# Grouped, partition-major input transfers at the start of an eight-core graph-attention kernel

## The chip, the cores and the metric
The kernel runs on the 8 cores of one Trainium2 chip. Each core computes 2 of the 16 batch items and never talks to another core. The metric is the device time, in microseconds, of the slowest core.

## The reference, cut to what matters
```python
# x (16, 512, 384), adj (16, 512, 512), weights (384, 384), all float32; 12 heads of 32
q = (x @ Wq.T).reshape(B, N, 12, 32)
k = (x @ Wk.T).reshape(B, N, 12, 32)
v = (x @ Wv.T + bv).reshape(B, N, 12, 32)
a = einsum('bnhd,bmhd->bhnm', q, k) * 384**-0.5 + adj[:, None]
a = where(all(a == 0, axis=-1)[..., None], -inf, a)     # rows with nothing in them
a = nan_to_num(softmax(a, axis=-1))
o = einsum('bhnm,bmhd->bnhd', a, v).reshape(B, N, 384)
return layernorm(x + o @ Wo.T + bo)
```

## The kernel before, in words
The 384 features lie as three tiles of 128 partitions. Matrix products of x and the weights are made in three parts, high by high, high by low and low by high: each operand is rounded into a "high" tile (ScalarE, `w_high_part` line 778 and `x_high_part` line 783, the latter for the left 256 columns; VectorE rounds the right 256 in `x_other_half`, line 890) and the rest goes into a "low" tile (VectorE, `x_low_part` line 894 and `w_low_part` line 884; GpSimd, line 427, for the weight pieces from the fifth on).

The weights come as eight pieces, named in `W_PIECES` (line 76) by matrix and columns: K0, Q0, K1, Q1, V, K2, Q2, O. K0 and Q0 make the keys and queries of head group 0. A group is four heads, and a batch item has three groups. A group has 16 units, each a head by a tile of 128 query rows; `unit` (line 136) gives their order. In the first eight units of the whole program the heads run inside, so units 0 to 3 use rows 0 to 127 and units 4 to 7 rows 128 to 255 of the adjacency; afterwards the row tile runs inside.

Each engine has an order written out by hand. TensorE starts with nine warm-up products on zeros (`keep_warm`, line 554). Then comes `first_pair` (line 572): three products of x tile 0 with K0, two warm-up products, three of x tile 0 with Q0, and twelve that use x tiles 1 and 2 with K0 and Q0 in turn. K1 follows, then four small products, then `burst(0)` (line 640), which makes the scores of units 0 to 3. ScalarE's order at the start (lines 840 to 854) is: x tile 0, K0, Q0, x tile 1, x tile 2, K1, then the first read of a finished product, key group 0 (line 803), then Q1, query group 0 (line 809), V, key group 1, and the exponentials. VectorE's (lines 1028 to 1048) is: half and low part of x tile 0, low parts of K0 and Q0, x tiles 1 and 2, low part of K1, low parts of the keys and queries, and the row maxima `row_max` (line 875), which wait for the adjacency.

All transfers are issued by the one queue of SyncE (lines 373 to 409). At the start these are x tile 0, K0, Q0, x tiles 1 and 2, K1, Q1, adjacency tile 0, V, adjacency tile 1, the bias of V, K2 and Q2. Then the queue waits for both parts of group 0's keys and queries and issues twelve `stack` copies (line 355) with adjacency tiles 2 and 3 between the sixth and the seventh. A semaphore for a transfer counts 16, and only the full count lets a reader go. Until they are rounded, the raw weights lie in memory that is later used for the turned probabilities (`pt`, slot 1) and for the residual. The raw x tiles have a tile of their own, `x_cols`. For the second batch item the x tiles are loaded into `x_cols` again, each behind a wait on the low parts of the first.

Of the kernel before, what the change touches and what calls it, by code (L numbers as in the profile page):

```python
# [16 lines left out]
F32 = mybir.dt.float32  # L17
# [11 lines left out]
P = 128  # L29
# [48 lines left out]
W_BY_VECTOR = 4  # L78
V_PIECE, O_PIECE = 4, 7


# [105 lines left out]

def build(nc, x_t, x, adj, w0, w1, w2, w3, w4, w5, w6, w7, bv, bo, out):
    weights = (w0, w1, w2, w3, w4, w5, w6, w7)
    with ExitStack() as ctx:  # L190
# [35 lines left out]


        w_early = pt[:, 1].rearrange("p a m n -> p (a m n)")
        w_late = resid[:, 0].rearrange("p t d -> p (t d)")

        def w_raw(i):

            width = [G * (cols.stop - cols.start) for _, cols in W_PIECES]
            if W_PIECES[i][0] == O:
                flat = w_late[:, 0:width[i]]
            else:
                first = sum(width[:i])
                flat = w_early[:, first:first + width[i]]
            return flat.rearrange("p (t o) -> p t o", t=G)

# [13 lines left out]

        w_loaded = [sem(f"w_loaded{i}") for i in range(len(W_PIECES))]
        bv_loaded, bo_loaded, resid_loaded = sem("bv_loaded"), sem("bo_loaded"), sem("resid_loaded")
        x_loaded = [sem(f"x_loaded{t}") for t in range(G)]
        adj_loaded = [sem(f"adj_loaded{t}") for t in range(NT)]
        stack_loaded = [[sem(f"stack_loaded{g}_{a}") for a in range(A)] for g in range(G)]
# [65 lines left out]
        @block.sync  # L325
        def _(sp):
            def load_w(i):
                src = weights[i]
                sp.dma_start(w_raw(i), src).then_inc(w_loaded[i], 16)

            def load_x(b, t):
                if b:

                    sp.wait_ge(x_lo_by_vector, t + 1)
                sp.dma_start(x_cols[:, t, :], x_t[b, t * P:(t + 1) * P, :]).then_inc(x_loaded[t], 16)

            def load_adj(b, t):
                sp.dma_start(adj_rows[:, t, :], adj[b, t * P:(t + 1) * P, :]).then_inc(adj_loaded[t], 16)

            def load_adj_half(b, half):  # L340

                sp.wait_ge(max_done, UNITS * b - UNITS_H * (HALVES - 1 - half))
                for n2 in range(PER_HALF):
                    load_adj(b, half * PER_HALF + n2)
# [24 lines left out]
            def store(b, t):  # L369
                sp.wait_ge(y_ready, NT * b + t + 1)  # L370
                sp.dma_start(out[b, t * P:(t + 1) * P, :], resid[:, b, t, :]).then_inc(stored, 16)

            load_x(0, 0)
            load_w(0)
            load_w(1)
            load_x(0, 1)
            load_x(0, 2)
            load_w(2)
            load_w(3)
            load_adj(0, 0)  # L380
            load_w(4)
            load_adj(0, 1)
            load_bias(bv_rows, bv, bv_loaded)
            load_w(5)
            load_w(6)

            def load_other_half():

                for t in range(PER_HALF, NT):
                    load_adj(0, t)  # L390

            stack(0, 0, load_other_half)
            load_w(7)
            load_bias(bo_rows, bo, bo_loaded)
            stack(0, 1)
            for t in range(G):
                load_x(1, t)
            load_resid(0)
            stack(0, 2)
            stack(1, 0, lambda: load_adj_half(1, 0))  # L400
            load_resid(1)
            load_adj_half(1, 1)
            stack(1, 1)
            stack(1, 2)
            for b in range(B):
                for t in range(NT):
                    store(b, t)

            sp.wait_ge(stored, 16 * NT * B)

        @block.gpsimd
        def _(pool):
# [20 lines left out]
            def x_parts(t):  # L433

                pool.wait_ge(x_loaded[t], 16 * B)
# [438 lines left out]
        def _(dve):  # L874
            def row_max(u):
                b, g, half, a, n2, t = unit(u)

                dve.wait_ge(adj_loaded[t], 16 * (b + 1))
                wait(dve, turned, u + 1 - SLOTS)
# [10 lines left out]
            def x_other_half(t):  # L890
                dve.wait_ge(x_loaded[t], 16)
                nc.vector.tensor_copy(xt_hi[:, t, HN:N], x_cols[:, t, HN:N]).then_inc(x_hi_by_vector, 1)

            def x_low_part(t):
                dve.wait_ge(x_hi_ready, t + 1)
                dve.wait_ge(x_hi_by_vector, t + 1)
                nc.vector.tensor_tensor(xt_lo[:, t, :], x_cols[:, t, :], xt_hi[:, t, :].bitcast(F32), ALU.subtract).then_inc(x_lo_by_vector, 1)

# [217 lines left out]
```

## Time and profile before
| | us |
|---|---|
| median of 3 runs | 162.51 |
| lowest and highest run | 161.71, 163.33 |
| the profiled execution, its own time | 161.65 |
| its span, the slowest core (core 2) | 159.8 |
| shortest span (core 7) | 159.1 |
| TensorE busy on core 2 | 151.8 (95%) |
| VectorE, ScalarE, GpSimd busy | 128.4, 121.0, 51.6 |

The span runs from the first to the last instruction of a core, and 1.85 us of the profiled execution lie outside it. TensorE is busy nearly throughout. In the page's strip of 40 slices, 4 us each, its first digit is 7, its second 6, and from the third on it reads 9 up to the third from the end.

### The profile page before, as it was taken

The numbers are of one execution on the slowest core, as the hardware profiler recorded it, in microseconds if no ns is written. First come the engines' busy times: TensorE is split into PE (matmuls) and PEld (weight loads), VectorE is DVE, ScalarE is ACT, GpSimd is POOL, SyncE is SP. The second block draws the span as 40 slices with busy tenths as digits, with TensorE's granted clock in tenths as the row PEclk, the third lists the DMA queues.
The fourth block names the chain that finished last, engine by engine and source line by source line (L and its number), as shares of the span: only waits on it lengthen the run. The fifth ranks groups of instructions, "written<-read, shape, count | busy, mean of one in ns | idle before, by whom it ended". The sixth has DMA issues, their size and how long they took to land.

```text
span 159.8 us, 3480 instructions; the slowest of 8 cores (159.1 to 159.8 us)
## 1 busy us (share of the span) xinstructions
PE 151.8 (95%) x1031; PEld 113.3 (71%) x1031; DVE 128.4 (80%) x332; ACT 121.0 (76%) x293; POOL 51.6 (32%) x92
## 2 busy tenths in 40 slices
PE   7699999999999999999999999999999999999960
PEld 2287879888558888548885869966598846868750
DVE  0466969988989997558798749998799996998793
ACT  3348679898678999949989968986969967896200
POOL 2002405008895682000412004750004880372212
PEclk9999999999999999999999999999999999999997
DMA  4996999995699008296247900007810111001022
GB/s 140 196 296 211 183 252 260 250 206 152 189 201 201 4 0 184 49 242 166 92 139 180 202 10 0 4 2 164 197 32 4 51 49 53 0 2 49 4 98 98
DMA packets 10674, 19.23 MB, mean 120 GB/s; under 512 B 1696, under 2 KB 4768, under 8 KB 10656
## 3 DMA queue, kind: packets, MB, share of 16 engines
q1 hardware_dynamic: 10656, 19.01, 46.8%
q8 instruction: 9, 0.15, 0.4%
q14 instruction: 9, 0.07, 0.2%
HBM read 8.00 MB, written 1.57 MB: 60 GB/s over the span
## 4 chain that ended last, share of the span: by engine, by line
PE 90%; DMA 3%; ACT 2%; DVE 1%; issue 1%; SPq 1%; POOLq 0%; POOL 0%; ACTq 0%
PE turn_bank L668 29%; PE chunk_bank L537 24%; PE o_bank L688 14%; PE score_bank L657 13%; DMA pt<-w 3%; PE score_bank L537 3%; PE chunk_bank L630 2%; PE turn_bank L569 1%; PE score_bank L637 1%; PE chunk_bank L592 1%; PE chunk_bank L569 1%; PE chunk_bank L602 1%; ACT w_hi L781 1%; POOLq L190 0%; DVE kq_parts L908 0%
## 5 line engine op out<-in xcount | busy, mean ns | idle before, releaser
L789 ACT ACTIVATE p_rows<-p_rows,neg_max 128x512 f32<-128x512 f32 x96 | 68.7, 717 | 8.4 <-DVE neg_max L881 8.0
L881 DVE CUSTOM_DVE_ANT_0 p_rows<-score_bank,adj_rows 128x512 f32<-128x512 f32 x94 | 62.6, 682 | 3.1 <-PE score_bank L657 1.8
L668 PEld LDWEIGHTS turn_bank<-ident,p_rows 128*128 128x128 f32 x384 | 45.4, 141 | 20.0 <-ACT p_rows L789 10.2
L668 PE MATMUL turn_bank<-ident,p_rows 128*128 128x128 f32 x384 | 58.8, 276 | 0.0
L837 ACT ACTIVATE pt<-turn_bank 128x512 f32<-128x512 f32 x52 | 30.7, 591 | 10.4 <-PE turn_bank L668 9.4
L657 PE MATMUL score_bank<-kq_stack 96*128 96x512 f32 x88 | 38.3, 435 | 0.0
L1025 DVE COPY pt<-turn_bank 128x512 f32<-128x512 f32 x44 | 30.2, 686 | 6.9 <-PE turn_bank L668 6.5
L688 PE MATMUL o_bank<-pt,v_rows 128*32 128x512 f32 (+1 forms) x224 | 23.5, 537 | 0.0
L789 ACT ACTIVATION_READ_ACCUMULATOR p_rows<-p_rows,neg_max 128x1 f32 x96 | 18.2, 190 | 0.0
L657 PEld LDWEIGHTS score_bank<-kq_stack 96*128 96x128 f32 x88 | 16.6, 189 | 0.9
L480 POOL TENSOR_TENSOR ot_lo<-o_cols,ot_hi 128x512 fp32r<-128x512 f32 x3 | 3.9, 1295 | 31.6 <-ACT ot_hi L828 31.6
L537 PE MATMUL chunk_bank<-xt_hi,w_hi 128*128 128x512 f32 x30 | 13.7, 455 | 0.0
L688 PEld LDWEIGHTS o_bank<-pt,v_rows 128*32 128x32 f32 x224 | 5.8, 109 | 9.7 <-issue 8.8
L537 PE MATMUL chunk_bank<-xt_hi,w_lo 128*128 128x512 f32 x30 | 11.8, 394 | 0.0
L537 PE MATMUL chunk_bank<-xt_lo,w_hi 128*128 128x512 f32 x30 | 11.7, 392 | 0.0
L480 POOL TENSOR_TENSOR xt_lo<-o_cols,xt_hi 128x512 fp32r<-128x512 f32 (+1 forms) x3 | 3.3, 1103 | 24.5 <-ACT xt_hi L828 24.5
L430 POOL TENSOR_TENSOR w_lo<-pt,w_hi 128x384 fp32r<-128x384 f32 (+1 forms) x3 | 4.7, 1571 | 20.0 <-ACT w_hi L781 20.0
L537 PE MATMUL chunk_bank<-w_hi,xt_hi 128*128 128x384 f32 x24 | 9.9, 413 | 0.0
L537 PE MATMUL chunk_bank<-w_lo,xt_hi 128*128 128x384 f32 x24 | 8.1, 338 | 0.0
L537 PE MATMUL chunk_bank<-w_hi,xt_lo 128*128 128x384 f32 x24 | 8.1, 337 | 0.0
L903 DVE TENSOR_TENSOR kq_parts<-chunk_bank,kq_parts 128x512 fp32r<-128x512 f32 x6 | 4.1, 690 | 4.8 <-ACT kq_parts L803 4.7
L881 DVE DVE_READ_ACCUMULATOR2_ANT neg_max<- 128x1 f32 x96 | 8.0, 83 | 0.0
(113 smaller groups left out, 211.6 us busy)
## 6 DMA issues: line engine op xcount, KB each, us to landing
kq_stack<-kq_parts SPq DMA_DIRECT2D x72, 128.0 KB, 2.5
adj_rows<-adj SPq DMA_DIRECT2D x8, 256.0 KB, 4.7
x_cols<-x_t SPq DMA_DIRECT2D x6, 256.0 KB, 4.4
resid<-x SPq DMA_DIRECT2D x2, 768.0 KB, 5.8
out<-resid SPq DMA_DIRECT2D x8, 192.0 KB, 1.9
pt<-w SPq DMA_DIRECT2D x6, 192.0 KB, 6.9
pt<-w SPq DMA_DIRECT2D x1, 576.0 KB, 9.1
resid<-w SPq DMA_DIRECT2D x1, 576.0 KB, 5.6
```

Of the source, the lines that this page charges most:

```text
L430: nc.gpsimd.tensor_tensor(w_lo[:, w, :, cols], w_raw(i), w_hi[:, w, :, cols].bitcast(F32), ALU.subtract).then_inc(w_lo_by_pool, 1)
L480: nc.gpsimd.tensor_tensor(lo[:, g, cols], o_cols[:, cols], hi[:, g, cols].bitcast(F32), ALU.subtract).then_inc(o_lo_ready, 1)
L537: last = pe.matmul(dst, left[i][:, t, left_cols], right[j][:, t, right_cols], start=(t == 0 and i == j), stop=(t == G - 1 and i == 1))
L569: return pe.matmul(bank[:, :], weight(w)[part][:, t, 0:P], x_part[:, t, :], start=(t == 0 and part == 0 and x_part is xt_hi), stop=(t == G ...
L657: pe.matmul(bank_of(u)[:, :], q_stack[:, slot, a, rows], k_stack[:, slot, a, :], start=True, stop=True).then_inc(scores_done, 1)
L668: last = pe.transpose(turn_bank[u % TURN_BANKS][:, m * P:(m + 1) * P], p_rows[:, u % SLOTS, m * P:(m + 1) * P], ident[:, :])
L688: last = pe.matmul(o_bank[a * HD:(a + 1) * HD, sum_cols(i)], v_rows[:, m, head:head + HD], keys, start=(m == 0), stop=(m == NT - 1), tile_ ...
L789: nc.scalar.activation(p_rows[:, u % SLOTS, :], p_rows[:, u % SLOTS, :], ACT.Exp, bias=neg_max[:, column(u):column(u) + 1], scale=-1.0, ac ...
L837: nc.scalar.activation(pt[:, h % PT_SLOTS, a, :, n2 * P:(n2 + 1) * P], turn_bank[u % TURN_BANKS][:, :].rearrange("p (m n) -> p m n", m=NT) ...
L881: nc.vector.tensor_tensor_reduce(p_rows[:, u % SLOTS, :], bank_of(u)[:, :], adj_rows[:, t, :], -1.0, BIG, ALU.add, ALU.min, neg_max[:, col ...
L903: nc.vector.tensor_tensor(kt_lo[:, slot, :], bank[:, :], kt_hi[:, slot, :].bitcast(F32), ALU.subtract).then_inc(kq_lo_ready, 1)
L1025: nc.vector.tensor_copy(pt[:, h % PT_SLOTS, a, :, n2 * P:(n2 + 1) * P], turn_bank[u % TURN_BANKS][:, :].rearrange("p (m n) -> p m n", m=NT ...
```

## The change
The host lays several inputs out by partition, so that what one transfer brings lies in one stretch for each partition. One transfer, `first`, brings x tile 0, K0 and Q0 (640 KB); a second, `x_others`, brings x tiles 1 and 2 (512 KB). Then come K1 with Q1 (384 KB), V, both adjacency tiles of the first half in one (512 KB), the bias of V, and K2 with Q2. V now stands before the adjacency. The thirteen transfers ahead of the first `stack` become seven. The other half of the adjacency is one transfer, where it was two, between the same stack copies; so are the halves of the second batch item. The raw x tiles of the first batch item lie in slot 2 of `pt`, so that the x loads of the second batch item have no wait of their own. The readers wait for the grouped transfers' semaphores. No instruction of the compute engines is added, removed or moved.

```diff
+W_TRANSFERS = [(0, 1), (2, 3), (4,), (5, 6), (7,)]
+FIRST_W = len(W_TRANSFERS[0]) * G * P
...
+        w_first = pt[:, 2].rearrange("p a m n -> p (a m n)")
...
+        def x_first(t):
+            first_col = 0 if t == 0 else FIRST_W + t * N
+            return w_first[:, first_col:first_col + N]
...
+            def load_x(t):
+                sp.dma_start(x_cols[:, t, :], x_t[t * P:(t + 1) * P, :]).then_inc(x_loaded[t], 16)
+            def load_adj(b, half):
+                tiles = slice(half * PER_HALF, (half + 1) * PER_HALF)
+                wait(sp, max_done, UNITS * b - UNITS_H * (HALVES - 1 - half) if b else 0)
+                sp.dma_start(adj_rows[:, tiles, :], adj[b, :, tiles, :]).then_inc(adj_loaded[half], 16)
...
-            load_x(0, 0)
-            load_w(0)
+            sp.dma_start(w_first[:, 0:N + FIRST_W], first).then_inc(w_loaded[0], 16)
+            sp.dma_start(w_first[:, N + FIRST_W:G * N + FIRST_W], x_others).then_inc(x_others_loaded, 16)
             load_w(1)
-            load_x(0, 1)
-            load_x(0, 2)
             load_w(2)
+            load_adj(0, 0)
+            load_bias(bv_rows, bv, bv_loaded)
             load_w(3)
-            load_adj(0, 0)
+            stack(0, 0, lambda: load_adj(0, 1))
             load_w(4)
-            load_adj(0, 1)
-            load_bias(bv_rows, bv, bv_loaded)
-            load_w(5)
-            load_w(6)
...
-                act.wait_ge(w_loaded[i], 16)
+                act.wait_ge(w_loaded[transfer_of(i)], 16)
...
-                act.wait_ge(x_loaded[t], 16)
-                nc.scalar.activation(xt_hi[:, t, 0:HN], x_cols[:, t, 0:HN], ACT.Copy).then_inc(x_hi_ready, 1)
+                act.wait_ge(x_others_loaded if t else w_loaded[0], 16)
+                nc.scalar.activation(xt_hi[:, t, 0:HN], x_first(t)[:, 0:HN], ACT.Copy).then_inc(x_hi_ready, 1)
...
-                dve.wait_ge(adj_loaded[t], 16 * (b + 1))
+                dve.wait_ge(adj_loaded[half], 16 * (b + 1))
```
In the new code `load_w(n)` loads transfer n of `W_TRANSFERS`.

## Rows read from the trace of the kernel before

**Rows 1.** Spans and mean granted TensorE clock of three of the cores.
```profile
core 2: 159.8 us, clock 0.994
core 5: 159.5 us, clock 0.998
core 7: 159.1 us, clock 0.989
```
**Rows 2.** The page, chain that ended last on core 2, shares of the span.
```profile
PE 90%; DMA 3%; ACT 2%; DVE 1%; issue 1%; SPq 1%; POOLq 0%; POOL 0%; ACTq 0%
```
**Rows 3.** The chain in order of time, core 2: start us, us, what.
```profile
1.63 5.50 DMA pt<-w
...
8.89 0.23 PE chunk_bank L569
...
11.51 0.70 ACT kq_parts L803 x2
```
**Rows 4.** Timeline, core 2: start, us, engine, line, work [idle before <-releaser].
```profile
0.73 0.39 SPq L335 DMA_DIRECT2D x_cols<-x_t  x1
3.89 0.42 ACT L785 ACTIVATE xt_hi<-x_cols 128x256 fp32r<-128x256 f32 x1 [1.89 <-DMA x_cols<-x_t]
4.94 0.47 PE L569 MATMUL chunk_bank<-xt_hi,w_hi 128*128 128x512 f32 x1
5.96 0.60 PE L556 MATMUL o_bank<-warm 128*128 128x512 bf16 x2
7.82 0.47 PE L569 MATMUL turn_bank<-xt_hi,w_hi 128*128 128x512 f32 x1 [1.25 <-ACT w_hi L781]
8.70 0.42 ACT L785 ACTIVATE xt_hi<-x_cols 128x256 fp32r<-128x256 f32 x1 [0.35 <-DMA x_cols<-x_t]
9.77 0.53 ACT L781 ACTIVATE w_hi<-pt 128x384 fp32r<-128x384 f32 x1 [0.65 <-DMA pt<-w]
```
**Rows 5.** Timeline of core 5, where Q0 landed earliest.
```profile
4.58 1.01 ACT L781 ACTIVATE w_hi<-pt 128x384 fp32r<-128x384 f32 x2 [0.35 <-DMA pt<-w]
5.25 0.51 PE L569 MATMUL chunk_bank<-xt_hi,w_hi 128*128 128x512 f32 x1
7.05 0.40 PE L569 MATMUL turn_bank<-xt_hi,w_lo 128*128 128x512 f32 x1
7.87 0.42 ACT L785 ACTIVATE xt_hi<-x_cols 128x256 fp32r<-128x256 f32 x1 [2.27 <-DMA x_cols<-x_t]
8.33 0.50 PE L569 MATMUL chunk_bank<-xt_hi,w_hi 128*128 128x512 f32 x1 [0.88 <-ACT xt_hi L785]
11.21 0.60 ACT L803 ACTIVATE kq_parts<-chunk_bank 128x512 fp32r<-128x512 f32 x1 [1.44 <-PE chunk_bank L569]
```
**Rows 6.** Timeline of core 0, rounding of Q0 and of x tile 2.
```profile
6.11 0.52 ACT L781 ACTIVATE w_hi<-pt 128x384 fp32r<-128x384 f32 x1 [1.07 <-DMA pt<-w]
9.24 0.42 ACT L785 ACTIVATE xt_hi<-x_cols 128x256 fp32r<-128x256 f32 x1 [0.90 <-DMA x_cols<-x_t]
```
**Rows 7.** Timeline of core 7, first read of key group 0.
```profile
10.73 0.60 ACT L803 ACTIVATE kq_parts<-chunk_bank 128x512 fp32r<-128x512 f32 x1 [1.03 <-PE chunk_bank L569]
```
**Rows 8.** Stretches of core 0: length, busy us of the engines, PEclk, DMA share, GB/s.
```profile
2.00:4.00 2.00, 2.00 (x6) 0.76 (x5) 0.22 (x1) 0.22 (x2) 0.10 (x1) 1.00 0.97 305
...
4.50:5.50 1.00, 1.00 (x3) 0.35 (x2) 0.86 (x2) 0.52 (x1) 0.00 (x0) 1.00 0.00 0
```
**Rows 9.** Core 2: Q1, issued near 3.5, and adjacency tile 1, issued 4.95; last column us to landing.
```profile
pt<-w SPq DMA_DIRECT2D x1, 192.0 KB, 7.1
adj_rows<-adj SPq DMA_DIRECT2D x1, 256.0 KB, 9.3
```
**Rows 10.** Timeline of core 2, the first row maximum.
```profile
15.31 0.69 DVE L881 CUSTOM_DVE_ANT_0 p_rows<-score_bank,adj_rows 128x512 f32<-128x512 f32 x1 [0.70 <-PE o_bank L637]
```
**Rows 11.** The waits of the SyncE queue on core 2 up to 40 us, the longest.
```profile
SPq L364 <- DVE kq_parts L908: 6.2, 1, 6.2
```
**Rows 12.** Timeline of core 2, the warm-up products.
```profile
1.18 3.69 PE L556 MATMUL o_bank<-warm 128*128 128x512 bf16 x9 [1.18 <-DVE warm L1028]
```

More of the change, by code:

```diff
@@ L185, in wait, with build @@
         engine.wait_ge(semaphore, count)
-def build(nc, x_t, x, adj, w0, w1, w2, w3, w4, w5, w6, w7, bv, bo, out):
-    weights = (w0, w1, w2, w3, w4, w5, w6, w7)
+def build(nc, first, x_others, k1_q1, v, k2_q2, o, x_t, x, adj, bv, bo, out):
+    weights = (first, k1_q1, v, k2_q2, o)
     with ExitStack() as ctx:
@@ L225, in build, with width, transfer_of, w_flat @@
         neg_mean, rstd, minus_half = sb("neg_mean", [P, NT, 1]), sb("rstd", [P, NT, 1]), sb("minus_half", [P, 1])
+        w_first = pt[:, 2].rearrange("p a m n -> p (a m n)")
         w_early = pt[:, 1].rearrange("p a m n -> p (a m n)")
         w_late = resid[:, 0].rearrange("p t d -> p (t d)")
-        def w_raw(i):
[L233 to L239, printed above, removed]
+        def width(i):
+            _, cols = W_PIECES[i]
+            return G * (cols.stop - cols.start)
+        def transfer_of(i):
+            return next(n for n, pieces in enumerate(W_TRANSFERS) if i in pieces)
+        def w_flat(pieces):
+            total = sum(width(i) for i in pieces)
+            if O_PIECE in pieces:
+                return w_late[:, 0:total]
+            if 0 in pieces:
+                return w_first[:, N:N + total]
+            first_col = sum(width(i) for i in range(len(W_TRANSFERS[0]), pieces[0]))
+            return w_early[:, first_col:first_col + total]
+        def w_raw(i):
+            pieces = W_TRANSFERS[transfer_of(i)]
+            first_col = sum(width(k) for k in pieces if k < i)
+            return w_flat(pieces)[:, first_col:first_col + width(i)].rearrange("p (t o) -> p t o", t=G)
+        def x_first(t):
+            first_col = 0 if t == 0 else FIRST_W + t * N
+            return w_first[:, first_col:first_col + N]
         kt_hi, kt_lo, qt_hi, qt_lo = (kq_parts[:, :, part] for part in (K_HI, K_LO, Q_HI, Q_LO))
@@ L253, in build @@
         last_bank = [chunk_bank[0]] + score_bank
-        w_loaded = [sem(f"w_loaded{i}") for i in range(len(W_PIECES))]
+        w_loaded = [sem(f"w_loaded{i}") for i in range(len(W_TRANSFERS))]
         bv_loaded, bo_loaded, resid_loaded = sem("bv_loaded"), sem("bo_loaded"), sem("resid_loaded")
-        x_loaded = [sem(f"x_loaded{t}") for t in range(G)]
-        adj_loaded = [sem(f"adj_loaded{t}") for t in range(NT)]
+        x_others_loaded, x_loaded = sem("x_others_loaded"), [sem(f"x_loaded{t}") for t in range(G)]
+        adj_loaded = [sem(f"adj_loaded{half}") for half in range(HALVES)]
         stack_loaded = [[sem(f"stack_loaded{g}_{a}") for a in range(A)] for g in range(G)]
@@ L326, in _, with load_w @@
         def _(sp):
[L327 to L344, printed above, removed]
+            def load_w(n):
+                sp.dma_start(w_flat(W_TRANSFERS[n]), weights[n]).then_inc(w_loaded[n], 16)
+            def load_x(t):
[4 more added lines that the diff above has]
+                sp.dma_start(adj_rows[:, tiles, :], adj[b, :, tiles, :]).then_inc(adj_loaded[half], 16)
             def load_bias(rows, src, loaded):
@@ L371, in store @@
                 sp.dma_start(out[b, t * P:(t + 1) * P, :], resid[:, b, t, :]).then_inc(stored, 16)
-            load_x(0, 0)
-            load_w(0)
+            sp.dma_start(w_first[:, 0:N + FIRST_W], first).then_inc(w_loaded[0], 16)
+            sp.dma_start(w_first[:, N + FIRST_W:G * N + FIRST_W], x_others).then_inc(x_others_loaded, 16)
             load_w(1)
-            load_x(0, 1)
-            load_x(0, 2)
             load_w(2)
+            load_adj(0, 0)
+            load_bias(bv_rows, bv, bv_loaded)
             load_w(3)
-            load_adj(0, 0)
+            stack(0, 0, lambda: load_adj(0, 1))
             load_w(4)
-            load_adj(0, 1)
-            load_bias(bv_rows, bv, bv_loaded)
-            load_w(5)
-            load_w(6)
[L387 to L393, printed above, removed]
             load_bias(bo_rows, bo, bo_loaded)
@@ L396, in _ @@
             for t in range(G):
-                load_x(1, t)
+                load_x(t)
             load_resid(0)
             stack(0, 2)
-            stack(1, 0, lambda: load_adj_half(1, 0))
+            stack(1, 0, lambda: load_adj(1, 0))
             load_resid(1)
-            load_adj_half(1, 1)
+            load_adj(1, 1)
             stack(1, 1)
@@ L433, in x_parts @@
             def x_parts(t):
-                pool.wait_ge(x_loaded[t], 16 * B)
+                pool.wait_ge(x_loaded[t], 16)
                 pool.wait_ge(kq_done, 2 * G)
@@ L890, in x_other_half @@
             def x_other_half(t):
-                dve.wait_ge(x_loaded[t], 16)
-                nc.vector.tensor_copy(xt_hi[:, t, HN:N], x_cols[:, t, HN:N]).then_inc(x_hi_by_vector, 1)
+                dve.wait_ge(x_others_loaded if t else w_loaded[0], 16)
+                nc.vector.tensor_copy(xt_hi[:, t, HN:N], x_first(t)[:, HN:N]).then_inc(x_hi_by_vector, 1)
             def x_low_part(t):
@@ L896, in x_low_part @@
                 dve.wait_ge(x_hi_by_vector, t + 1)
-                nc.vector.tensor_tensor(xt_lo[:, t, :], x_cols[:, t, :], xt_hi[:, t, :].bitcast(F32), ALU.subtract).then_inc(x_lo_by_vector, 1)
+                nc.vector.tensor_tensor(xt_lo[:, t, :], x_first(t), xt_hi[:, t, :].bitcast(F32), ALU.subtract).then_inc(x_lo_by_vector, 1)
             def chunk(kind, index, b, bank):
@@ L1104 @@
     matrices = (L0_gnn_Wk, L0_gnn_Wq, L0_gnn_Wv, L0_gnn_Wo)
-    shared = {f"w{i}": rows(matrices[w], cols) for i, (w, cols) in enumerate(W_PIECES)}
-    shared |= {"bv": L0_gnn_bv, "bo": L0_gnn_bo}
-    split = {"x_t": x.transpose(0, 2, 1), "x": x, "adj": adj}
+    flat = [rows(matrices[w], cols).reshape(P, -1) for w, cols in W_PIECES]
+    k0_q0, k1_q1, v, k2_q2, o = (np.concatenate([flat[i] for i in pieces], axis=1) for pieces in W_TRANSFERS)
+    shared = {"k1_q1": k1_q1, "v": v, "k2_q2": k2_q2, "o": o, "bv": L0_gnn_bv, "bo": L0_gnn_bo}
     shared = {name: np.ascontiguousarray(a) for name, a in shared.items()}
-    own = [shared | {name: np.ascontiguousarray(a[c * B:(c + 1) * B]) for name, a in split.items()} for c in range(CORES)]
+    x_cols = x.transpose(0, 2, 1)
+    adj_rows = adj.reshape(BATCHES, NT, P, N).transpose(0, 2, 1, 3)
+    own = []
+    for c in range(CORES):
+        mine = slice(c * B, (c + 1) * B)
+        x_0, *others = x_cols[c * B].reshape(G, P, N)
+        split = {"first": np.concatenate([x_0, k0_q0], axis=1), "x_others": np.concatenate(others, axis=1),
+                 "x_t": x_cols[c * B + 1], "x": x[mine], "adj": adj_rows[mine]}
+        own.append(shared | {name: np.ascontiguousarray(a) for name, a in split.items()})
     args = {name: nc.dram_tensor(name, a.shape, mybir.dt.from_np(a.dtype), kind="ExternalInput").ap() for name, a in own[0].items()}
```

## The prediction, made before the changed kernel ran
> **What bounds the kernel now.** I read the spans first, because the slowest of eight cores is the time. They lie within 0.7 us, and the granted clock is near full on all [rows 1]. The page's chain is next: 90% of it is TensorE and 3% is transfers [rows 2]. In order of time, the chain of core 2 has its one transfer near the start, 5.50 us of waiting for a weight piece issued at about 1.6; it lands at 7.13 and is Q0 [rows 3]. From there the chain runs through the first products to ScalarE's first read of key group 0 at 11.51, and no transfer stands in it again. So only what moves that read, which I call R, can move the end. The cores say that it does so one to one: R is 11.51, 11.21 and 10.73 on cores 2, 5 and 7 [rows 3, 5, 7], their spans are 159.8, 159.5 and 159.1 [rows 1], and the difference is 148.3, 148.3 and 148.4. The sum is therefore made for R on the slowest core and added to the profiled execution's 161.65 (span 159.8 and 1.85 around it). The median of the runs, 162.51, is 0.86 above that, and I carry the difference over to it.
>
> **What waits for what, part by part.** R needs three things, and I price each by its new transfer.
>
> First, `first` must have landed (call its time F), with x tile 0, K0 and Q0 in it. Before, these came one by one, and the pieces covered each other. On core 2 x tile 0 was there at 3.89, the first product ran at 4.94, all three for K0 and two warm-up products were done at 6.56, and TensorE then stood idle for 1.25 us until Q0 was rounded [rows 4]. With one semaphore that work waits for the last byte of Q0. Rounding x tile 0 and K0 up to the first product takes 4.94 - 3.89 = 1.05 us [rows 4]. The products of x tile 0 with both pieces, warm-up included, can be read where Q0 came early, on core 5: 7.05 - 5.25 plus one step of 0.23 is 2.03 us [rows 3, 5]. The twelve other products and the step to ScalarE take 11.21 - 8.33 = 2.88 us [rows 5]. Together R cannot be before F + 5.96. Break-even with 11.51 needs F at 5.55.
>
> When does F come? It holds just the bytes of the old x tile 0, K0 and Q0, in the same place of the queue, so its nearest rows are the landings of Q0, at most 5.1 on core 5 (both pieces are rounded in one stretch of 1.01 from 4.58), 6.11 on core 0 and 7.13 on core 2 [rows 3, 5, 6]. From below, F is bounded by what 16 engines give: after a start near 2.0, 655 KB at the 305 GB/s of core 0 [rows 8] take 2.1 us, and adding half a us until a reader sees it gives 4.7. From above it is 7.13. I take 6.1, the middle row: the slowest core counts, which speaks for later, and there are a third as many rows to fetch and two fewer semaphores ahead of it, which speaks for earlier. R is then 12.06.
>
> Second, `x_others` (landing at X). From the rounding of x tile 1 to R core 5 takes 11.21 - 7.87 = 3.34 us, with x tile 2's work hidden in it, though that came 0.8 us later [rows 5]. Now both tiles come together, so R is at least X + 3.34. Its bytes end where x tile 2's ended, which was rounded at 8.70 on core 2 and at 9.24 on core 0 [rows 4, 6]. It is the second transfer issued, where x tile 2 was the fifth, and an issue takes 0.39 us [rows 4]. That matters where the engines ran dry: on core 0 they moved nothing from 4.50 to 5.50 [rows 8]. From below, 1.18 MB from 2.0 on at those 305 GB/s [rows 8] and half a us give X = 6.4, from above it is 9.24; I take 8.5, near core 2's row, where no such hole was seen. R is at least 11.84, less than the 12.06 from `first`.
>
> Third, K1 with Q1 (at Z). ScalarE rounds K1 ahead of R, 0.53 us [rows 4], so R is at least Z + 0.53. Q1 was issued near 3.5 and landed 7.1 later, at 10.6 [rows 9], and the pair ends with the same bytes: R at least 11.1. This does not bind, but it caps any gain at about 0.4 us unless the whole stream comes faster.
>
> So R goes from 11.51 to 12.06, and the cost is 0.55 us. Its ends are F = 4.7 (then Z, X or F itself holds R near 10.7 to 11.1) and F = 7.13 (R = 13.1, a cost of 1.6).
>
> The rest costs nothing, and this is its cover. Seven issues instead of thirteen free the SyncE queue sooner, but it then waits for the low part of the queries, 6.2 us before [rows 11]. V comes 256 KB earlier. The first adjacency half now ends with what used to be adjacency tile 1, issued at 4.95 and landed 9.3 later, at 14.25 [rows 9]; the first row maximum is at 15.31 [rows 10], so 1.06 us cover it. If that cover were gone, units 0 to 3, ScalarE's exponentials and TensorE's first transposes would wait for it; if R is later, the cover grows. The bias of V and K2 with Q2 still precede the stacks and are used long after. The other adjacency half saves one issue between the stack copies, which nothing in the chain waits for [rows 2]. The waits of the second item's x loads were long met, so dropping them moves nothing. The slot borrowed for raw x is first written by unit 16's probabilities.
>
> A rule speaks for more gain than I allow. Core 2 shows x tile 0, issued at 0.73, ready at 3.89, about 3.1 us for 256 KB [rows 4]. The Trainium skill, "DMA: Bandwidth & Descriptors", section "Anatomy of one DMA", puts the cost at a fixed 2.0 us plus the bytes at 436 GB/s, and its section "Rules for kernel authors" says to coalesce small transfers into large ones. By that estimate F is 4.2 and R about 10.2. The measured landings of the same bytes do not follow it.
>
> **Rivals.**
> *The hole closes.* The engines of core 0 moved nothing for a us while x tile 1 was due by the queue's order [rows 8]. If this came from many small transfers standing in the queue, larger and earlier ones flow through. Then every core looks like core 5: F about 4.9, R = 10.86, with Z and X earlier too. That is -0.65 us, 161.9. For it speaks core 5 with its early Q0 [rows 5]; against it, core 2 waited for Q0 longest though its three pieces were issued before any of this [rows 3].
>
> *TensorE's clock falls in the longer gap.* This is the one that ends clearly slower. The nine warm-up products took 3.69 us, 0.41 each, against 0.23 a product later [rows 3, 12]: the first is the pace of 1.2 GHz for 512 columns, the second that of 2.4 GHz, though the granted clock reads 1.00 [rows 8]. They end at 4.87. The next product is now at F + 1.05, a gap of 2.3 us at my F; the gap of 1.25 us before did no harm [rows 4]. It decides if a gap over 1.25 us costs the fast pace. Six products and two warm-up ones then take 8 x 0.41 = 3.3 us instead of 2.03, and some of the other twelve cost 0.18 more each: 1.3 to 3.4 us on top of 0.55. At the lower end, which I take, 164.4; at the upper 166.5. No row shows so long a gap with the pace after it.
> The Trainium skill, "TensorE: Matmul & The Clock Gate", section "Part 1: The HAM clock gate", says that the gate sets half or full rate by how busy the engine was of late.
>
> *Nothing changes.* If F is near 5.6 and X near 8.2, R stays at 11.5 and the time at 162.5. The bytes and their order are the same, which speaks for it.
>
> *The adjacency half binds.* It would have to land after 15.4, over 1 us later than its last tile did; the price is that lateness, some 0.5 us: 163.0 or more.
>
> **How the numbers follow.** My forecast, x tile 0's work made serial behind `first`, costs 0.55: 163.1, chance 0.49, its own range 162.4 to 164.1. The closed hole at 161.9 has 0.19, no change at 162.5 has 0.14, the clock at 164.4 has 0.14, the adjacency half 0.04. About 1%, 1.6 us, is what a measurement of this kernel can tell from no change. The forecast lies inside it except for its upper end (0.06 of its chance) and the clock rival outside it by most of its chance (0.11); with some for the adjacency half and for the scatter of the runs (161.71 to 163.33), slower by over 1% gets 0.21. Faster by over 1% needs the closed hole and more than its price: 0.07. The rest, 0.72, is within 1%. The range must take in the closed hole with the scatter, 161.4, and the clock rival, 164.5.
>
> **What would show it.** Right: the first rounding of x tile 0 at about 6.1 on the slowest core, where it was at 3.89 on core 2; no idle time of TensorE between K0's and Q0's products but a gap of over 2 us ahead of them; R near 12.1; spans still R + 148.3. The closed hole: first rounding below 5.3. The clock: first products over 0.4 us apart after the gap. The adjacency half: a VectorE wait on adj_rows near 15. Wrong altogether: spans that no longer follow R, so a wait further on.

## The result and the profile after

The changed kernel takes 165.39 us, the median of 4 runs from 164.72 to 165.58. The kernel before took 162.22 beside it. The ratio is 1.0167, with a 95% interval of 1.0117 to 1.0217: slower by 1.7%. The ratios, here and below, use only fast executions, in which neither half of the chip ran at a lower clock, while the medians take in all (a few of e6, e10 and e11 were slow), so the two need not agree (the medians here give 1.0195). The forecast was 163.1 and its range ended at 164.5, so the sign was right and the size was not.

The profiled execution took 164.72 us with a span of 162.9. Its cores no longer have spans within 0.7 us, as they had in the kernel before [rows 1]. Spans and mean granted clocks:

```profile
core 0: 159.9 us, clock 0.998
core 1: 162.9 us, clock 0.987
core 2: 160.2 us, clock 0.998
core 3: 162.8 us, clock 0.988
core 4: 161.9 us, clock 0.987
core 5: 162.6 us, clock 0.989
core 6: 161.5 us, clock 0.996
core 7: 159.4 us, clock 0.995
```

Three cores are near where all stood before (159.1 to 159.8); five lie 1.9 to 3.3 us above 159.6. The chain in order of time on the slowest one, core 1, shows what happened to them. It answers to [rows 3]; columns are start, length and what:

```profile
0.73 6.34 DMA pt<-first
...
7.09 0.42 ACT xt_hi L791
...
8.06 1.55 PE chunk_bank L575 x3
9.61 0.88 PE o_bank L562 x2
10.49 1.28 PE turn_bank L575 x3
...
12.17 0.23 PE turn_bank L575
...
14.57 0.69 ACT kq_parts L809 x2
```

Two things are to be seen. The first transfer stands in the chain for 6.34 us, and nothing can begin before it has landed. And the products after it take 0.43 us each or more (1.55 for three, 0.88 for two, 1.28 for three), while those from 12.17 on take 0.23. R, ScalarE's first read of key group 0, comes at 14.57 where it was at 11.51 on the slowest core, 3.06 us later; the profiled times, 164.72 and 161.65, differ by 3.07.

Stretches of core 3 and, below them, of core 2 give the clock. The columns are those of [rows 8]: stretch and length, busy us of TensorE, its weight loads, VectorE, ScalarE and GpSimd, granted clock, DMA share, GB/s.

```profile
5.20:8.60 3.40, 0.54 (x2) 0.34 (x2) 1.36 (x3) 1.34 (x4) 0.00 (x0) 1.00 0.92 240
8.60:12.00 3.40, 3.40 (x9) 2.16 (x10) 2.83 (x7) 1.15 (x3) 0.00 (x0) 0.50 1.06 333
...
5.20:8.60 3.40, 2.89 (x11) 2.09 (x12) 2.81 (x6) 1.61 (x5) 0.00 (x0) 1.00 0.96 249
8.60:12.00 3.40, 3.40 (x16) 2.82 (x15) 1.73 (x3) 1.69 (x5) 0.00 (x0) 1.00 0.98 181
```

Core 3 was busy for only 0.54 of 3.4 us, and in the next stretch the granted clock reads 0.50, that is 1.2 GHz: 9 products where core 2 makes 16. The timeline of core 3 has the gap in brackets:

```profile
8.06 0.47 PE L575 MATMUL chunk_bank<-xt_hi,w_hi 128*128 128x512 f32 x1 [2.86 <-ACT w_hi L787]
...
14.58 0.60 ACT L809 ACTIVATE kq_parts<-chunk_bank 128x512 fp32r<-128x512 f32 x1 [4.29 <-PE chunk_bank L575]
```

The trace records the fall on cores 1, 3, 4 and 5. Core 6 is another kind: its granted clock reads 1.00 throughout, yet its products start 0.43 us apart until 9.9 and 0.23 us apart from then on. Before a first recorded change the column reads 1.00 at either pace (the nine warm-up products took 4.02 us on core 6, 0.45 each, beside 1.00), so the pace of the products has to be read beside it. Two of its products:

```profile
7.53 0.63 PE L575 MATMUL chunk_bank<-xt_lo,w_hi 128*128 128x512 f32 x1
7.96 0.63 PE L575 MATMUL chunk_bank<-xt_hi,w_lo 128*128 128x512 f32 x1
```

Set side by side, for the eight cores (F is the first rounding of x tile 0, X that of x tile 1, R as in the prediction, all in us):

| core | F | X | R | R - F | span - R | clock |
|---|---|---|---|---|---|---|
| 0 | 4.87 | 6.61 | 10.87 | 6.00 | 149.0 | full |
| 1 | 7.09 | 9.20 | 14.57 | 7.48 | 148.3 | half 8.6 to 12.0 |
| 2 | 4.74 | 7.18 | 10.71 | 5.97 | 149.5 | full |
| 3 | 7.09 | 8.50 | 14.58 | 7.49 | 148.2 | half 8.6 to 12.0 |
| 4 | 6.27 | 7.93 | 13.57 | 7.30 | 148.3 | half 7.4 to 10.8 |
| 5 | 6.70 | 9.03 | 14.30 | 7.60 | 148.3 | half 8.8 to 12.3 |
| 6 | 6.00 | 8.38 | 13.04 | 7.04 | 148.5 | half pace until 9.9 |
| 7 | 5.15 | 7.72 | 11.15 | 6.00 | 148.3 | full |

At full clock R - F is 6.0, the 5.96 of the sum. On core 1 the loss can be split by the prediction's own terms: of the 3.06 us, 0.55 were forecast, 0.99 are F at 7.09 instead of 6.1, and 1.52 are R - F at 7.48 instead of 5.96.

F lies between 4.74 and 7.09. Cores 0 and 1 split into an early one (4.87) and a late one (7.09), so do cores 2 and 3 (4.74 and 7.09); cores 6 and 7 do so less. In another run of the same kernel the spans were 162.8, 160.7, 163.4, 160.0, 163.3, 159.5, 159.1 and 162.3: in every pair one is late again, but not always the same one. A third had 159.5 and 160.3 on cores 0 and 1, so a pair need not have a late core.

On the early cores 0 and 2 something else appears: their spans are R + 149.0 and R + 149.5 instead of 148.3. The timeline of core 2:

```profile
14.76 1.17 ACT L787 ACTIVATE w_hi<-pt 128x1152 fp32r<-128x1152 f32 x1 [2.13 <-DMA pt<-v]
...
15.98 0.69 DVE L887 CUSTOM_DVE_ANT_0 p_rows<-score_bank,adj_rows 128x512 f32<-128x512 f32 x1 [2.17 <-DMA adj_rows<-adj]
```

V and the grouped adjacency half arrive too late for core 2, and the adjacency half also for core 0, where VectorE waits 1.75 us for it. It costs them some of their gain and the metric nothing, since they are not the slowest.

### The profile page after: what moved, and what is told of

Read it like the earlier page. It is cut to its first block, busy times and chain, and to the rows that moved or that the text cites. A ratio compares the mean times of both kernels' runs of the same rounds, so it can differ in the third digit from the quotient of the medians.

```text
span 162.9 us, 3471 instructions; the slowest of 8 cores (159.4 to 162.9 us)
## 1 busy us (share of the span) xinstructions
PE 153.4 (94%) x1031; PEld 114.2 (70%) x1031; DVE 128.3 (79%) x332; ACT 120.7 (74%) x293; POOL 51.6 (32%) x92
## 4 chain that ended last, share of the span: by engine, by line
PE 90%; DMA 4%; ACT 2%; DVE 1%; issue 1%; POOLq 0%; POOL 0%; ACTq 0%
PE turn_bank L674 28%; PE chunk_bank L543 24%; PE o_bank L694 14%; PE score_bank L663 13%; DMA pt<-first 4%; PE score_bank L543 3%; PE chunk_bank L575 2%; PE chunk_bank L636 2%; PE turn_bank L575 1%; PE score_bank L643 1%; PE chunk_bank L598 1%; PE chunk_bank L608 1%; PE o_bank L562 1%; ACT w_hi L787 1%; POOLq L194 0%
## 5 line engine op out<-in xcount | busy, mean ns | idle before, releaser
L674 PEld LDWEIGHTS turn_bank<-ident,p_rows 128*128 128x128 f32 x384 | 45.4, 141 | 20.0 <-ACT p_rows L795 10.3
```

Source lines behind the costliest of these rows:

```text
L674: last = pe.transpose(turn_bank[u % TURN_BANKS][:, m * P:(m + 1) * P], p_rows[:, u % SLOTS, m * P:(m + 1) * P], ident[:, :])
```

## The experiments

The theory after the result: one semaphore for x tile 0, K0 and Q0 holds back work that was done while Q0 was still on its way, which costs R = F + 6.0 instead of being hidden, and the gap this leaves makes TensorE's clock fall. The rivals: lateness of the transfer alone; the long rows; the other grouped transfers.

| kernel | median us | ratio to before | 95% interval |
|---|---|---|---|
| changed kernel | 165.39 | 1.0167 | 1.0117 to 1.0217 |
| e1, changed, 20 warm-up products | 163.27 | 1.0091 | 1.0067 to 1.0114 |
| e2, changed, first transfer in three | 163.78 | 1.0106 | 1.0064 to 1.0148 |
| e3, changed, short rows | 166.80 | 1.0315 | 1.0287 to 1.0343 |
| e4, before, first three merged | 165.08 | 1.0195 | 1.0168 to 1.0222 |
| e5, before, work held (table load moved) | 166.79 | 1.0289 | 1.0264 to 1.0313 |
| e6, before, work held | 165.63 | 1.0180 | 1.0110 to 1.0251 |
| e7b, before, work held, 20 warm-up products | 163.44 | 1.0090 | 1.0066 to 1.0113 |
| e7, changed, the rest after the first | 165.27 | 1.0192 | 1.0153 to 1.0231 |
| e8, before, x tiles 1 and 2 merged | 164.56 | 1.0151 | 1.0097 to 1.0204 |
| e9, changed, first five single | 162.14 | 1.0022 | 0.9996 to 1.0048 |
| e10, before, x tile 0 and K0 merged | 163.45 | 1.0055 | 1.0021 to 1.0090 |
| e11, e9 with x tile 0 and K0 merged | 162.60 | 1.0012 | 0.9977 to 1.0048 |

The kernel before took 161.9 beside all of e1 to e11.

**e1: the gap filled.**
```diff
-WARM_MATMULS = 9
+WARM_MATMULS = 20
```


> The changed kernel with 20 warm-up products instead of 9 and nothing else. In the changed kernel cores 1, 3, 4 and 5 show the granted clock fall to a half near 8.6 us after TensorE stood idle from 4.9 us to the first product at 8.1, and R (ScalarE's first read of key group 0) came 7.3 to 7.6 us after the landing F of the first transfer; on cores 0, 2 and 7, at full clock, it came 6.0 after. Clock theory: with the gap filled the clock does not fall, R = F + 6.0 on every core, the slowest core gains about 1.5 us and the median is near 163.9. Rival, lateness alone: the clock costs nothing that counts and the time stays at 165.4. Rival, warm-up in the way: twenty products end after the rounding, so cores with an early F get slower and the slowest stays where it is.

Nearly half of the loss is gone: 1.0167 became 1.0091. Core 1, late as before, in its timeline:

```profile
3.71 4.25 PE L562 MATMUL o_bank<-warm 128*128 128x512 bf16 x14
...
6.74 0.42 ACT L791 ACTIVATE xt_hi<-pt 128x256 fp32r<-128x256 f32 x1 [4.73 <-DMA pt<-first]
...
12.71 0.60 ACT L809 ACTIVATE kq_parts<-chunk_bank 128x512 fp32r<-128x512 f32 x1 [2.42 <-PE chunk_bank L575]
```

R - F is 5.97, where late cores had 7.0 to 7.6, and no core's clock fell. The clock theory stands and "lateness alone" falls. (The expectation puts the start of the gap at 4.9 us; on cores 1 and 3 of the changed kernel the warm-up ended at 5.20.) The third view holds in part: core 3, whose F was early at 4.82, kept the half pace until about 7.2, so its warm-up lasted until 8.6 and R came at 13.10, the latest of all cores. Core 1 still ended last, at R + 149.9; in the other four executions, which were 1.1 us faster, no core's span was above 161.4. The chain of core 1 leads over the SyncE queue to a stack copy that landed 9.88 us later. On it lies the issue of the grouped second half of the adjacency, between the stack copies, with 1.72 us:

```profile
18.72 0.61 SPq L382
...
19.37 1.72 SPq L362
```

That issue was put at no cost in the sum. It took 1.28 to 2.03 us on all eight cores of this run and 0.57 to 0.59 on those of the changed kernel, and the chain passes through it on cores 1 and 3 alone (R + 149.9 and R + 148.7). What made it slow is open, and so is how much of the 1.6 us of core 1 beyond 148.3 it caused.

**e2: the first transfer in three again.**
```diff
-            sp.dma_start(w_first[:, 0:N + FIRST_W], first).then_inc(w_loaded[0], 16)
+            sp.dma_start(w_first[:, 0:N], x_0).then_inc(x_0_loaded, 16)
+            sp.dma_start(w_first[:, N:N + G * P], k_0).then_inc(w_loaded[0], 16)
+            sp.dma_start(w_first[:, N + G * P:N + FIRST_W], q_0).then_inc(q_0_loaded, 16)
```


> The changed kernel with its first transfer issued as three again (x tile 0, K0, Q0, each with its own tensor and semaphore); x tiles 1 and 2, K1 with Q1, and the adjacency stay grouped. Theory, one semaphore makes the work of x tile 0 serial: R falls back to about 11.5 on the slowest core, no core's clock falls, and the time is 162 to 163. Rival, bandwidth race between cores (large rows let one core of a pair take more): x tiles 1 and 2 in 4 KB rows still land late on one core of each pair, R near 12.3 to 12.6 on the slowest, 163.5. Rival, the grouped adjacency: cores with early R wait 1.7 to 2.2 us for it as cores 0 and 2 of the changed kernel do, so the slowest core stays above 163.

It wins a part only, 1.0106: the time is above the 162 to 163 that the theory said. Now the second grouped transfer decides. Core 0:

```profile
9.44 0.72 ACT L794 ACTIVATE xt_hi<-pt 128x256 fp32r<-128x256 f32 x2 [1.65 <-DMA pt<-x_others]
12.82 0.60 ACT L812 ACTIVATE kq_parts<-chunk_bank 128x512 fp32r<-128x512 f32 x1 [1.55 <-PE chunk_bank L578]
```

12.82 - 9.44 is 3.38, the X + 3.34 of the sum. X is 8.5 to 9.5 on all cores, so this is no race in which some win. On core 7 the wait for X left a second gap, the granted clock was at half from 10.7 to 14.1, and R was 14.48. Of the ten executions five took 162.7 to 163.3 us and five, this one among them, 164.3 to 164.7; in each of the slower five one or two cores had a span of 162 or more and a mean clock of 0.985 or less. The adjacency rival did not show: no core waited for it.

**e3: short rows.**
```diff
-            sp.dma_start(w_first[:, 0:N + FIRST_W], first).then_inc(w_loaded[0], 16)
+            sp.dma_start(w_first[:, 0:N + FIRST_W].rearrange("p (c n) -> p c n", c=4), first.rearrange("c p n -> p c n")).then_inc(w_loaded[0], 16)
```


> The changed kernel with the same first transfer, one issue and one semaphore, but its 640 KB read in 512 rows of 1280 bytes instead of 128 rows of 5120. Theory, long rows start a race for bandwidth: in the changed kernel F is 4.7 to 5.2 on cores 0, 2 and 7 and 7.1 on cores 1 and 3; with short rows F is even again, 5.5 to 6.5 on all, R at most 12.5, median 163 to 164. Rival, lateness comes from the last of 16 DMA engines whatever the rows: F spreads as before, 4.8 to 7.1, and the time stays at 165.4. Rival, short rows cost rate: F is later everywhere, 7.5, and the time is 166.

The theory of long rows falls. The pairs are as uneven (F 5.68 and 9.32 on cores 0 and 1, 8.45 and 5.55 on 6 and 7) and F is later everywhere, so the view that short rows cost rate comes nearest. At this place long rows are better than short ones; what makes one core late is something else.

**e4: that merge alone.**
```diff
-            load_x(0, 0)
-            load_w(0)
-            load_w(1)
+            sp.dma_start(w_first[:, 0:N + 2 * G * P], first).then_inc(w_loaded[0], 16)
```


> The kernel before with only its first three transfers (x tile 0, K0, Q0) made into one of 5120-byte rows; all others single and in their old order. Theory, the loss is all in this merge: F up to 7 on the slowest core, the clock falls there, R near 14 to 14.6 and the time is that of the changed kernel, 165.4. Rival, the grouped x tiles and weights carry part of it: the time is between, about 163.5 to 164.5.

The whole loss is there, 1.0195: by itself this merge costs as much as all of them. Core 2, then core 7 behind the dots:

```profile
5.38 0.42 ACT L789 ACTIVATE xt_hi<-pt 128x256 fp32r<-128x256 f32 x1 [3.38 <-DMA pt<-first]
...
11.38 0.60 ACT L807 ACTIVATE kq_parts<-chunk_bank 128x512 fp32r<-128x512 f32 x1 [2.44 <-PE chunk_bank L573]
...
7.00 0.42 ACT L789 ACTIVATE xt_hi<-pt 128x256 fp32r<-128x256 f32 x1 [4.99 <-DMA pt<-first]
...
14.95 0.60 ACT L807 ACTIVATE kq_parts<-chunk_bank 128x512 fp32r<-128x512 f32 x1 [5.37 <-PE chunk_bank L573]
```

With F at 5.38 a core is as fast as before (R 11.38, R - F 6.00). With F at 7.00 R is 3.4 us later than the 11.51 of before, and R - F is 7.95: on core 7 the products kept the half pace until 12.8.

Two other cores of the same run show that the gap alone does not set the pace. Core 3, then core 6 behind the dots, the first product with the gap ahead of it:

```profile
7.04 0.47 PE L573 MATMUL chunk_bank<-xt_hi,w_hi 128*128 128x512 f32 x1 [1.85 <-ACT w_hi L785]
...
5.87 0.76 PE L573 MATMUL chunk_bank<-xt_hi,w_hi 128*128 128x512 f32 x1 [0.67 <-ACT w_hi L785]
```

After 1.85 us core 3 has R - F at 5.97, the full pace; after 0.67 us core 6 has 7.40.

**e5: the work held, every transfer single.**
```diff
                 act.wait_ge(x_loaded[t], 16)
+                if t == 0:
+                    act.wait_ge(w_loaded[0], 16)
+                    act.wait_ge(w_loaded[1], 16)
```
and the same on VectorE.

> The kernel before with all its transfers as they are, but the rounding of x tile 0 also waits until K0 and Q0 have landed. It has the serial work of the merged transfer without its landing. Theory: the whole loss comes from holding the work back and the clock that falls meanwhile; Q0 lands at 6.1 to 7.1, so F is 7.1 on the slowest core, R there 13.1 at full clock and 14.5 where it falls, and the time is 163.5 to 165, near the 165.1 to 165.4 of the merged kernels. Rival, the merged transfer lands later on one core of each pair than three single ones do: with single ones F stays at or under 7.1 and fewer cores lose the clock, so this kernel is at 163 to 163.5, clearly under the merged ones.

This came out slower than both theories said, for a reason of its own. On core 0:

```profile
6.88 1.28 ACT L788 ACT_TABLE_LOAD   x1 [6.88 <-DMA pt<-w]
8.17 0.42 ACT L788 ACTIVATE xt_hi<-x_cols 128x256 fp32r<-128x256 f32 x1
```

The function table had been loaded while ScalarE waited for data; the added waits put it behind them. The run holds those 1.28 us besides the held work, so the next one takes them out.

**e6: the same with the table load ahead.**
```diff
+            act.wait_ge(warm_ready, 1)
+            nc.scalar.activation(early[:, :], warm[:, 0:1], ACT.Copy)
             x_high_part(0)
```


> The kernel before with x tile 0's rounding held until K0 and Q0 have landed, as in the last such run, but with a one-element Copy on ScalarE ahead of it, because the table load of 1.28 us had moved behind the wait there (it ran from 6.9 to 8.2). Theory: F falls to the landing of Q0, 6.3 to 7.1, on every core; R is F + 6.0 at full clock and F + 7.1 to 7.6 where the clock falls, 14.2 to 14.7 on the slowest, and the time is 165 to 165.5, that of the kernel with x tile 0, K0 and Q0 in one transfer (165.1). So the landing of the merged transfer is then no later on the slowest core than the last of three single ones. Rival, the race between neighbours makes the merged transfer later: this kernel is then under 164.3.

1.0180 beside 1.0195 for the merged one (e4) and 1.0167 for the changed kernel; the intervals overlap. With all thirteen transfers as before, holding the work back is enough to make the whole loss. The slowest core, 1, has F at 7.09, the latest F of the changed kernel too:

```profile
7.09 0.42 ACT L789 ACTIVATE xt_hi<-x_cols 128x256 fp32r<-128x256 f32 x1 [4.87 <-DMA pt<-w]
8.06 0.77 PE L570 MATMUL chunk_bank<-xt_hi,w_hi 128*128 128x512 f32 x1 [3.37 <-ACT w_hi L782]
...
15.66 0.60 ACT L807 ACTIVATE kq_parts<-chunk_bank 128x512 fp32r<-128x512 f32 x1 [6.30 <-PE chunk_bank L570]
```

A stretch of the same core, with the granted clock third from the end:

```profile
8.00:11.00 3.00, 2.94 (x7) 1.93 (x8) 2.79 (x7) 1.36 (x4) 0.00 (x0) 0.50 0.97 326
```

Its clock stayed at half from 7.5 to 14.3. So the merged transfer lands no later on the slowest core than three single ones, and the rival of this run falls. On the other cores the single ones are, if anything, later: F is 6.5 or more on six cores here and on two in e4.

**e7b: the held work with the gap filled.** The same kernel with `WARM_MATMULS = 20`.

> The held kernel with 20 warm-up products. Clock theory: no core's granted clock falls, R is F + 6.0, 12.9 to 13.1 on the slowest, and the time is 163.4 to 163.6, that is 1.5 us or more under the held kernel with 9. Rival, the clock is not the cause: it stays where the held kernel is, or later by the time the extra products take.

1.0090, and no core's clock fell. R - F is 5.96 to 6.02 on five cores; on the other three the twenty products were still running when the data came. On the slowest, core 6, data and not the warm-up decide:

```profile
7.43 0.42 ACT L789 ACTIVATE xt_hi<-x_cols 128x256 fp32r<-128x256 f32 x1 [5.21 <-DMA pt<-w]
13.39 0.60 ACT L807 ACTIVATE kq_parts<-chunk_bank 128x512 fp32r<-128x512 f32 x1 [3.37 <-PE chunk_bank L570]
```

The four kernels make a square: merged or held, 9 or 20 warm-up products, 1.0167 and 1.0091 against 1.0180 and 1.0090. About half of the loss is the serial work behind a late F and half the clock, whichever way the work is held back; core 1 of the changed kernel said the same, 1.54 and 1.52 us.

**e7: the rest issued when the first has landed.**
```diff
+            sp.wait_ge(w_loaded[0], 16)
             sp.dma_start(w_first[:, N + FIRST_W:G * N + FIRST_W], x_others).then_inc(x_others_loaded, 16)
```


> The changed kernel, but x tiles 1 and 2 and all that follows are issued only when the first transfer has landed. Theory, a race between two cores: the core that finishes first goes on with its next transfers and takes bandwidth from its neighbour, whose F is 7.1 against 4.8. With this pause F on the late cores falls to 5.5 to 6, the clock falls on fewer cores, but x tiles 1 and 2 come 1 to 2 us later; time 163.5 to 164.5. Rival, the lateness is of one straggling DMA engine and not of the neighbour: F still reaches 7, x tiles 1 and 2 land at 10 or later, R is over 13.5 everywhere and the time is 166 or more.

F is 4.6 to 5.8 on all eight cores; the late ones are gone. So in this run F is no longer late once the traffic queued behind the first transfer is held back, which speaks against a slow engine of its own. That the neighbour's traffic does it is argued from the pairs, not shown, since a core's own next transfers were held as well. The time did not improve and lies above the 163.5 to 164.5 of the theory, because X is late instead. Core 4:

```profile
5.78 0.42 ACT L792 ACTIVATE xt_hi<-pt 128x256 fp32r<-128x256 f32 x1 [3.77 <-DMA pt<-first]
11.13 0.72 ACT L792 ACTIVATE xt_hi<-pt 128x256 fp32r<-128x256 f32 x2 [4.11 <-DMA pt<-x_others]
14.48 0.60 ACT L810 ACTIVATE kq_parts<-chunk_bank 128x512 fp32r<-128x512 f32 x1 [1.24 <-PE chunk_bank L576]
```

**e8: x tiles 1 and 2 merged, in the kernel before.**
```diff
-            load_x(0, 1)
-            load_x(0, 2)
+            sp.dma_start(x_cols[:, 1:G, :], x_others).then_inc(x_loaded[1], 16)
```


> The kernel before with only x tiles 1 and 2 made into one transfer of 4096-byte rows. Theory from the sum, R is at least X + 3.35 and X is where x tile 2 landed before, 8.3 to 9.2: R 11.7 to 12.6, time 162.4 to 163.0 beside 161.9 of before. Rival, free: larger rows land earlier and the time stays at 161.9.

Slower than either said, 1.0151. X is 8.9 to 9.4 on all cores, where x tile 1 was ready at 7.4 to 7.9; that alone gives R 12.2 to 12.8. On cores 0, 2, 3 and 4 the clock also fell. Core 0, the rounding of both tiles and, below, a later stretch:

```profile
9.31 0.72 ACT L784 ACTIVATE xt_hi<-x_cols 128x256 fp32r<-128x256 f32 x2 [1.42 <-DMA x_cols<-x_others]
```

```profile
10.20:13.40 3.20, 3.20 (x9) 2.52 (x8) 1.61 (x4) 0.25 (x1) 0.00 (x0) 0.50 0.93 282
```

So each of the two merges costs 1.5% or more by itself and both together not more than one. In the changed kernel the wait for `first` covers the one for `x_others`: R - X is 3.4 to 6.1 there, at or above 3.34 on every core.

**e9: what is left.** The changed kernel with x tiles 0, 1 and 2, K0 and Q0 as five single transfers.
```diff
-            sp.dma_start(w_first[:, 0:N + FIRST_W], first).then_inc(w_loaded[0], 16)
-            sp.dma_start(w_first[:, N + FIRST_W:G * N + FIRST_W], x_others).then_inc(x_others_loaded, 16)
...
+            sp.dma_start(x_first(1), x_1).then_inc(x_1_loaded, 16)
+            sp.dma_start(x_first(2), x_2).then_inc(x_2_loaded, 16)
```


> The changed kernel with x tiles 0, 1 and 2, K0 and Q0 all as single transfers again; only K1 with Q1, K2 with Q2 and the adjacency halves stay grouped, with V ahead of the adjacency. Theory: what remains costs and gains nothing, R is 11.3 to 11.6, time within 0.5 us of 161.9. Rival, the order x tile 0, K0, Q0, x tiles 1, 2 with fewer issues behind it lets the stream start denser and takes 0.5 us off. Rival, the adjacency half now lands too late on cores with early R: 0.5 to 1 us slower, seen as a VectorE wait on adj_rows.

1.0022, an interval that holds 1. The pairs of later weights, the adjacency halves in one transfer and V ahead of them together cost and bring nothing that can be measured. They are not free on every core, though. In the profile the slowest core, 7, waited for K1 with Q1:

```profile
12.01 0.52 ACT L792 ACTIVATE w_hi<-pt 128x384 fp32r<-128x384 f32 x1 [2.82 <-DMA pt<-k_q]
12.44 0.58 ACT L814 ACTIVATE kq_parts<-chunk_bank 128x512 fp32r<-128x512 f32 x1
```

R is 12.44 there, and the other cores had 10.8 to 12.0.

**e10 and e11: only x tile 0 with K0.** One 448 KB transfer in place of the first two, in the kernel before and in e9.

> The kernel before with only x tile 0 and K0 in one transfer (448 KB); Q0 and all others single. Theory: both landed within 0.8 us of each other before and only their pair lets work start, so nothing is held back; one issue of 0.45 us less ahead of Q0 and x tile 1. R 11.0 to 11.5, time 161.4 to 161.9, same as before or a little under. Rival, any merge ahead of the first product lets a core's clock fall or its landing straggle: 163 or more.

> x tile 0 with K0 in one transfer, Q0, x tile 1 and x tile 2 single, then K1 with Q1, V, the adjacency half in one and the rest as in the changed kernel. Theory: the sum of the run with only the rest grouped (162.1 beside 161.9) and of the merge of x tile 0 with K0 (0 to -0.5): 161.6 to 162.1. Rival, early R meets the late adjacency half, a VectorE wait on adj_rows of 0.5 us or more: 162.5.

Neither beats the kernel before: e10 is slower by 0.55%, with an interval clear of 1, where 161.4 to 161.9 us was expected, and e11 cannot be told from it. In the profile of e10 six cores have R at 10.3 to 10.7 and one 10.9, all earlier than the slowest was, but core 4 had F at 4.88, kept the half pace until 10.0, and had R at 12.50. Its first products, after a gap of no more than 0.66 us, show the slow pace in their starts, 0.56 and 0.43 apart:

```profile
5.86 0.77 PE L574 MATMUL chunk_bank<-xt_hi,w_hi 128*128 128x512 f32 x1 [0.66 <-ACT w_hi L786]
6.42 0.63 PE L574 MATMUL chunk_bank<-xt_lo,w_hi 128*128 128x512 f32 x1
6.85 0.63 PE L574 MATMUL chunk_bank<-xt_hi,w_lo 128*128 128x512 f32 x1
```

In e11 cores 2, 4 and 7 kept the half pace as long, with R at 12.45 to 12.73, and core 1, with R at 10.55, waited 1.51 us for the adjacency half. Seven early cores do not help the metric.

## Why the prediction failed, step by step

- **What bounds the kernel** held. The slowest core's span is R + 148.3 again, and the loss in R (3.06) is the loss in time (3.07). Only the early cores 0 and 2, which do not count, left that line.
- **The term F + 5.96** held: 5.97 to 6.00 on the three cores at full clock.
- **F itself** was mis-sized. I took the middle row, 6.1, and the slowest core had 7.09, just under the upper bound of 7.13. R would have been 13.05 with it, 1.0 us more. For a metric of the slowest core the latest row was the one to take, and [rows 3] had it, with Q0 landing at 7.13; e7b, with Q0 single, shows F up to 7.43, so the upper bound itself was a little low.
- **The clock** was the failed step that mattered most. The sum put it at nothing; it stood as a rival with a chance of 0.14 and was what happened, on five of eight cores. Its place was right and its price was at the low end or below: R - F was 1.0 to 1.6 us above 6.0 on those cores, 1.52 above 5.96 on the slowest, where 1.3 to 3.4 was said. e1 and e7b show it by taking it away. The prediction weighed one gap of 2.3 us against one of 1.25 us that had done no harm. But the metric asks if all eight cores keep the full pace, and a core can fail to with a gap of 0.67 us (e4).
- **X + 3.34** held as a bound (e2 3.38, e7 3.35, at full pace). It did not bind in the changed kernel, as said, and it would have without the first merge (e2, e8). X at 6.6 to 9.2 lies inside the bounds 6.4 and 9.24.
- **Z + 0.53** did not bind in the changed kernel, as said. It did on core 7 of e9, where K1 was rounded at 12.01.
- **The closed hole** (-0.65 us, chance 0.19): the hole did close, on every core. From 4.50 to 5.50 the eight cores moved 140 to 348 GB/s, core 0 among them 294 where it had moved nothing [rows 8]. But only cores 0, 2 and 7 came near the R of 10.86 that was named for it (10.71 to 11.15). On the others F was late all the same, so a closed hole is not enough for an early F.
- **The cover of the adjacency** missed on the early cores. It was set against R of the slowest; core 2, with R 0.8 us earlier, needs the half earlier by as much. And it was ready there only at 15.98, 1.7 us after the 14.25 of its last tile before, which is by itself more than the cover of 1.06.
- **The queue, K2 with Q2, the other adjacency half, the dropped waits** cost nothing that can be measured, as e9 shows together. The one exception seen is the slow issue in the profile of e1.

The estimate from the Trainium skill, "DMA: Bandwidth & Descriptors", section "Anatomy of one DMA", 2.0 us plus the bytes at 436 GB/s, gave F at 4.2 and R near 10.2. That fit is stated for transfers issued by GpSimd, while SyncE issues these. The earliest core had F at 4.74 and R at 10.71 and the latest 7.09 and 14.58, so here the estimate is a floor for the luckiest core. The advice in the section "Rules for kernel authors" of the same page, to coalesce small transfers, names those under 64 KB as mostly overhead; the smallest merged here held 192 KB. The other page of the Trainium skill, "TensorE: Matmul & The Clock Gate", section "Part 1: The HAM clock gate", says that the rate follows how busy the engine was of late, and the traces agree: on core 3, after TensorE stood idle for 2.86 us, the granted clock reads 0.50.

## What to carry to other kernels

One semaphore for several inputs is only free when nothing can start on the first of them; before merging, add up the work that now hides behind the later ones, here 3.1 us from x tile 0's rounding to the last product with it. Then ask what the engine that must wait will do in the gap, because a TensorE that loses its clock pays again for the products behind it, 0.43 us instead of 0.23 for each. And take the latest of all cores for each landing, not the middle one. Grouping the transfers whose data were needed late cost nothing that could be measured in e9, and it brought nothing either.

## What the runs showed of the hardware

- Neighbouring cores load at unequal rates. In the changed kernel core 0 got 321 GB/s from 2 to 4 us and core 1 238, and cores 2 and 3 got 323 and 225. That such a pair shares something on the way from memory is suggested by this and not shown. Cores 0 and 1:

```profile
2.00:4.00 2.00, 2.00 (x6) 0.76 (x5) 0.00 (x0) 0.00 (x1) 0.09 (x1) 1.00 0.86 321
...
2.00:4.00 2.00, 2.00 (x6) 0.76 (x5) 0.00 (x0) 0.01 (x1) 0.09 (x1) 1.00 0.88 238
```

- F differed by up to 3.6 us between neighbours (e3, 9.32 and 5.68) though both run the same program. Holding back the later transfers removed the late cores (e7, F 4.6 to 5.8). What makes one core late is open.
- The half clock came in two ways. The granted clock was recorded to fall after a gap (2.86 us on core 3 of the changed kernel, 3.37 on core 1 of e6; on core 0 of e8 after two gaps of 0.86 and 0.68 us between the first products). Or it was never recorded to change, but the products kept the pace of the warm-up and doubled it only at 9.9 us (core 6 of the changed kernel) or 12.8 (core 7 of e4). The second needs little: 0.66 us ahead of the first product on core 4 of e10, while gaps of 1.25 us on core 2 of the kernel before and 1.85 us on core 3 of e4 left the pace at full. The length of the gap alone does not decide it; what does is open.
- With rows of 1280 bytes instead of 5120 the same 640 KB landed later: F was 9.32 on the latest core against 7.09, and 5.55 on the earliest against 4.74.
